# Causal polynomial attention: a denser set of denominator steps summed by DMA, and key loads two chunks ahead

## What was changed

Among the steps off the diagonal, chunks 4 to 7 now have those with key block i mod 5 equal to 1 or 3 summed by DMA (before: i mod 3 = 1 in chunks 4 to 6, i mod 4 = 2 in chunk 7); chunks 2 and 3 keep their rules. In groups after the first, the keys and values of chunks 0 to 2 are still loaded in the last chunk of the group before; those of chunk 3 follow chunk 0 of their own group, and those of chunk c from 4 on follow chunk c-2. The loads of weight slices into the ring of powers at the end wait for a sum too, where the slot's last step is one of `by_dma`.

```diff
--- before.py
+++ after.py
@@ -737,7 +737,8 @@
         wider = [st for st in diagonals if st not in chunk_end]
         AP, MASKS = len(on_act), len(wider)
         by_dma = [st for st in range(S) if st not in diagonals and
-                  (steps[st][1] % 3 == 1 if 3 <= steps[st][0] < NCH - 1 else steps[st][0] >= 2 and steps[st][1] % 4 == 2)]
+                  (steps[st][1] % 5 in (1, 3) if steps[st][0] >= 4 else steps[st][1] % 3 == 1 if steps[st][0] == 3
+                   else steps[st][0] == 2 and steps[st][1] % 4 == 2)]
         summed = [j for j in range(NCH) if any(steps[st][0] == j for st in by_dma)]
 
 
@@ -904,6 +905,9 @@
 
                 w, h = n // 2, n % 2
                 sp.wait_ge(step_used, g * S + chunk_end[NCH - 1] - BPC - 1)
+                last_in_slot = S - POWBUF // HALVES + n // HALVES
+                if last_in_slot in by_dma:
+                    wait_sum(sp, g, last_in_slot, n % HALVES)
                 sp.sem_inc(load_open, 1)
                 sp.dma_start(raw_second[n], raw_next[w][:, h * HALF_ROWS:(h + 1) * HALF_ROWS, :]).then_inc(half_loaded[w], 16)
 
@@ -934,7 +938,8 @@
             first = [(chunk_end[c - 2] + 1.5 if c > 1 else -20 + c, load_queries, c, 0) for c in range(NCH)]
             first += [(chunk_end[c - 2] + 1.6 if c > 1 else -20 + c + 0.5, load_keys, c, 0) for c in range(NCH)]
             later = [(chunk_end[c - 2] + 1.5 if c > 1 else (0.3 if c == 1 else LAST_START - S + 1.5), load_queries, c, 0) for c in range(NCH)]
-            later += [(LAST_START - S + BPC * c + BPC - 1 + WEIGH_LAG + 1.5, load_keys, c, 0) for c in range(NCH)]
+            later += [(LAST_START - S + BPC * c + BPC - 1 + WEIGH_LAG + 1.5 if c < 3 else chunk_end[max(0, c - (3 if c == 3 else 2))] + 1.6, load_keys, c, 0)
+                      for c in range(NCH)]
             later += [(at - S, stage, n, 1) for at, stage, n in after]
 
             def group(g):
```

## The program it belongs to

```python
def reference(x, w_qkv, w_out, ln_scale, ln_bias, w_gate, w_up, w_down, c, wmod):
    sa, ca, ga, sb, cb, gb = split(silu(c) @ wmod)          # ga, gb kept at least 0.25 in size
    h = layernorm(x) * (1 + ca) + sa                        # x: 1 x 4096 x 512
    q, k, v = split(h @ w_qkv)                              # 16 heads of 32
    q, k = layernorm(rope(q)), layernorm(rope(k))           # over a head, with ln_scale, ln_bias
    a = tril(einsum('bhnd,bhmd->bhnm', q, k) ** 4)
    out = einsum('bhnm,bhmd->bhnd', a / a.sum(-1), v)
    x = x + ga * (out @ w_out)
    h = layernorm(x) * (1 + cb) + sb
    h = silu(h @ w_gate) * (h @ w_up)
    h = keep_two_largest_of_four(h)                         # 2:4 sparsity
    return x + gb * (h @ w_down)
```

## Baseline

| | |
|---|---|
| timed runs | 2792.52 us median (2790.27 to 2794.59) |
| profiled execution | 2788.57 us, span 2786.8 us |
| busy share of the span | PE 98%, DVE 75%, ACT 61%, POOL 18% |
| granted clock of TensorE | 0.996 |
| sums by DMA | 264 transfers of 512 KB, 5.7 us median from issue to landing |
| queue 0, which carries the sums | 146.82 MB, its packets took 25.1% of 16 engines' span |
| denominator matmuls (L1019) | 363 to 1647 us of the span, x3552, 417.2 us busy |

### Profiler output for the unedited kernel

One profiled execution on the slowest core, in us unless ns is written; L12 is line 12 of the kernel. 1 busy time (PEld: TensorE's weight loads), 2 busy tenths in 40 slices (PEclk: granted clock), 3 DMA queues, 4 the chain that ended last, 5 costly groups with the idle time before them and its releaser, 6 DMA issues. The chain is left out here.

```text
span 2786.8 us, 59143 instructions
## 1 busy us (share of the span) xinstructions
PE 2743.4 (98%) x24144; PEld 1310.3 (47%) x24144; DVE 2080.1 (75%) x2208; ACT 1691.8 (61%) x2207; POOL 495.3 (18%) x414
## 2 busy tenths in 40 slices
PE   8999999999999999999999989999999999999999
PEld 6888733333333333333333334455545554555454
DVE  5777789998999989999999887655555555555555
ACT  5677688999898889898999964222222222222222
POOL 4888701211112101211012101000000000000000
PEclk9999999999999999999999999999999999999999
DMA  5444558879578867778568653010101010101000
GB/s 172 133 109 114 141 132 180 197 158 199 142 171 180 176 148 172 178 169 191 131 145 179 130 144 121 31 46 1 46 1 46 0 46 1 46 0 46 1 16 16
DMA packets 218803, 296.57 MB, mean 106 GB/s; under 512 B 96304, under 2 KB 145456, under 8 KB 217008
## 3 DMA queue, kind: packets, MB, share of 16 engines
q0 software_dynamic: 40320, 146.82, 25.1%
q1 hardware_dynamic: 178224, 146.09, 18.6%
HBM read 111.97 MB, written 42.20 MB: 55 GB/s over the span
## 5 line engine op out<-in xcount | busy, mean ns | idle before, releaser
L1100 ACT ACTIVATE work<-pair_ps 128x1024 f32<-128x1024 f32 (+3 forms) x1152 | 1037.6, 965 | 82.8 <-PE pair_ps L980 77.0
L1327 DVE TENSOR_TENSOR powers<-work 128x2048 f32<-128x2048 f32 x404 | 905.9, 2283 | 73.2 <-ACT work L1100 71.1
L980 PE MATMUL pair_ps<-first_q,shared 128*32 128x512 f16 (+3 forms) x9216 | 635.8, 363 | 10.6 <-ACT work L1100 5.0
L1000 PE MATMUL pair_ps<-powers,shared 128*32 128x512 f32 (+3 forms) x4608 | 554.3, 558 | 1.7 <-ACT work L1100 1.7
L980 PEld LDWEIGHTS pair_ps<-first_q,shared 128*32 128x32 f16 x9216 | 237.8, 97 | 614.9 <-issue 442.2
L1019 PE MATMUL pair_ps<-powers,ones 128*32 128x512 f32 (+3 forms) x3552 | 417.2, 546 | 0.0
L1672 ACT ACTIVATE shared<-ring,unscale 128x512 f32<-128x512 f32 x128 | 88.0, 687 | 509.1 <-PE ring L1578 509.1
L1592 PE MATMUL y_ps<-w_down,kept 128*128 128x512 f16 x1488 | 326.2, 379 | 0.0
L1749 DVE SCALAR_TENSOR_TENSOR work<-ring,unscale,shared 128x512 f32<-128x512 f32 x128 | 95.8, 748 | 288.4 <-ACT shared L1672 284.5
L1170 POOL DMA_DIRECT2D power_sum<-powers x216 | 186.4, 920 | 674.5 <-DVE powers L1327 355.3
L1592 PEld LDWEIGHTS y_ps<-w_down,kept 128*128 128x128 f16 x1488 | 145.6, 98 | 176.1 <-issue 4.0
(11 more groups left out here) (201 smaller groups left out, 3404.4 us busy)
## 6 DMA issues: line engine op xcount, KB each, us to landing
power_sum<-powers POOLq DMA_DIRECT2D x264, 512.0 KB, 5.7
shared<-qk_scr SPq DMA_DIRECT2D x128, 128.0 KB, 4.9
first_q<-qk_scr SPq DMA_DIRECT2D x128, 128.0 KB, 3.5
x_in<-in_x SPq DMA_DIRECT2D x32, 256.0 KB, 2.9
v_scr<-v_out SPq DMA_DIRECT2D x32, 256.0 KB, 2.5
qk_scr<-qk_round SPq DMA_DIRECT2D x32, 256.0 KB, 2.4
qk_scr<-qk_rest SPq DMA_DIRECT2D x32, 256.0 KB, 2.5
shared<-v_scr SPq DMA_DIRECT2D x32, 256.0 KB, 5.5
```

The source lines that it names most:

```text
L980: mm = pe.matmul(score_pair[g, u][r * D:(r + 1) * D, h, n0:], k_stack[i // BPC][:, hh, m0:m0 + D], q_stack[j % QBUF][:, hh, n0:], start=Tr ...
L1000: mm = pe.matmul(sums_pair[g, j][hh * D:(hh + 1) * D, 0, n0:], v_grp[:, i, hh * D:(hh + 1) * D], both(powers, st, POWBUF)[:, hh, n0:], sta ...
L1100: act.activation(half(squares, u, SQBUF)[:, :, n0:], score_pair[g, u][:, :, n0:], ACT.Square).then_inc(squares_ready, 1)
L1327: dve.tensor_tensor(pw[:, :, :], sq[:, :, :], sq[:, :, :], ALU.mult).then_inc(dve_powers, 1)
```

## Forecast, written ahead of the run

The prediction took TensorE to set the pace in the attention stage: 27.5 us saved, minus 9 for VectorE and 8 for waits on sums, about 10 us gained, so 2782 us, range 2766 to 2808.

## Measured

New time over old: 1.0346, so slower.

The kernel after takes 2887.95 us (median of 4 runs, 2885.38 to 2892.89) against 2792.64 before (four runs, three of them those of the table): ratio 1.0346, interval 1.0334 to 1.0359, so 95 us slower where 10 us faster was forecast. It lies in the attention stage: its chunks 5, 6 and 7 together last 96 us longer, of 100.5 us between the two profiled spans. TensorE is busy about as long as before although 256 matmul instructions are gone; the rest is waiting.

What follows compares the result with a forecast made beforehand.

Steps and rivals of the forecast that it cites:

- TensorE is the pace, and 27.5 us leave it, of which about 18.5 come through: Attention stage: 32 more summed steps each spare TensorE 0.86 us of denominator matmuls, 27.5 us in all, less 9 us.
- 9 were taken off for VectorE: Chunks 4 to 7: VectorE's limited idle time takes back 9 us of TensorE's 27.5 us; chunks 4 and 5 give about nothing.
- The moved key loads cost nothing: Attention stage: the key loads move inside the stage and cost no engine time.
- The sums just fit, at 2 us a group: End of chunk 6 or 7: chunk 6's ten sums just fit; waiting costs 2 us a group, 8 in all.
- The engine time: DMA sums: 2.65 us of all 16 engines per half, so 10.6 of every 11.2 us before any load.
- The link of the chain: Serial chain of DMA sums: it advances at about 5.8 us, from 6.4 and 5.2 us seen when it waited for DMA.
- The way to the other side, about 36 us: Chunks 4 to 7: 35 sums need 238 us against about 226; TensorE waits 9 us a group, about 2810 us; slower 0.27.
- 6.8 us for a link: Slower case, chain of sums: at near-full DMA engines it advances only every 6.8 us.

## Looking back

### Why the prediction was wrong

**The main cause of the outcome.** Two of five steps summed by DMA ask the 16 DMA engines for nearly all the time that they have, and the loads of queries, keys, values and weights come on top. A half of a step costs 2.78 us of all engines, so two steps need 11.1 of the 11.2 us in which they come; over a stretch with no load beside them the sums alone filled the engines to 96.3%. The last sum of chunks 5, 6 and 7 was therefore late in every group, and TensorE waited 60.8 us for it, VectorE 69.3 us for buffer slots whose sum had not landed. With the same matmuls and 192 sums in place of 328 the kernel took 2771.29 us, with all 328 sums at half their width 2773.04, with all of them in full 2887.95: the added DMA work cost about 117 us.

**TensorE is the pace, and 27.5 us leave it, of which about 18.5 come through.** Right in what comes through. With the matmuls taken out and fewer sums the kernel gained 21.6 us (ratio 0.9924, 0.9907 to 0.994) and, with all sums at half their width, about 20 (0.9932, 0.9915 to 0.9949). TensorE's busy time fell by 21.8 us (2743.4 to 2721.6) in the first of these, not by 27.5. So 6 to 8 us do not come through, where 9 were taken off for VectorE; that it is VectorE which takes them was not shown.

**The moved key loads cost nothing.** Right by itself: with the keys and values loaded two chunks ahead and the sums left as before the kernel took 2791.81 us, the same as before (0.9986 to 1.0006). What was not seen is that they matter once the sums are dense: without the move the denser sums took 2914.58 us, 26.6 more than with it.

**The sums just fit, at 2 us a group.** This is the step that failed: 8 us were charged for the waits on sums, and they cost 117, 29 a group. Three of its terms were wrong, and all in the same direction.

- *The engine time.* 2.65 us for a half is an average over the whole queue, with 48 plain copies and 16 weight transfers in it. A half that adds up costs 2.78 us, so the sums need 11.1 of the 11.2 us, not 10.6. And even 10.6 of 11.2, "before any load", is 95%, with no place for the loads.
- *The link of the chain.* 5.8 us is the mean of 6.4 and 5.2 us, but the first is not a link: in the kernel before, the sum of one half of a step is issued at 905.47 us and that of the other half at 911.88. GpSimd issues the halves in turn, and the lines below, second half at 900.10 and first half at 913.11, are the ones next to these two. So the sum before that of 911.88 on the same half is the one of 900.10. This link took 11.8 us, beside a load of 1 MB of weights (loads had 31.6% of the engines from 900 to 912 us). The next link of that half, up to 917.03 us, took 5.2, with no load beside it. In the kernel after it is the same: 5.2 to 6.2 us undisturbed, 9.9 and 11.6 us with loads on the same engines (57.3% for sums, 44.6% for loads).
- *The loads.* They had no term at all in the price of a link, though the chain has to pass such bursts in the late chunks of every group.

The lines of the kernel before, directly ahead of 905.47 us and directly behind 911.88 us:

```profile
900.10 0.85 POOL L1170 DMA_DIRECT2D power_sum<-powers  x1 [1.00 <-DMA power_sum<-powers]
913.11 0.86 POOL L1170 DMA_DIRECT2D power_sum<-powers  x1 [0.38 <-issue]
```

**The way to the other side, about 36 us.** The mechanism was named and its size was a third of what it is; its 6.8 us for a link lies well below the 9.9 and 11.6 us that were measured beside loads. Two more things were not in it:

- The shortage was spread over the four chunks as if a late sum could be made good in the next one. It could not. The last late sum also owns a slot in the ring of powers, so VectorE waited for it as TensorE did (they went on at 906.22 and 906.24 us, after idle times of 5.95 and 9.68 us), and the next chunk's second sum could not start before. In that case GpSimd issued the new chunk's first sum at 900.90 us and its second at 914.31, and in between, from 910.2 to 915.0 us, the DMA engines stood nearly idle, at a share of 0.02. The shortage is paid in each chunk anew: 7.1, 6.9 and 10.6 us in chunks 5, 6 and 7 of the first group.
- After the longest of these waits, 9.7 us, TensorE runs at a granted clock of 0.50 for some 4 us, and a group of eight matmuls takes 1.94 us where 1.03 is normal; after eleven of the twelve waits at least a part of the sum's matmuls is slowed like this. TensorE was busy 29.6 us longer than in the kernel with the same matmuls and fewer sums, and about 24 us of it are the halved clock, an estimate from the 48.4 us that it was busy at 0.50.

Not settled: whether the same bytes in more and shorter chains would do better. With 96.3% of the engines taken by sums alone there is little to win, but it was not tried. Nor was a ring of powers with more slots, which would let VectorE go on while the last sum of a chunk is still under way.

### What to carry to other kernels

Before moving work from a compute engine to DMA, add up the engine time of the transfers over the stretch in which they run, loads included; here 95% for one stream was already too much. Take the price from a stretch in which only that kind of transfer runs, not from the share of a queue that carries other kinds too. Where a chain of transfers ends in something that two engines need (here a total and a buffer slot), a late end is not absorbed but restarts everything behind it, so price it for every stage and add what each wait costs in TensorE's clock. A placement of loads that is worth nothing today can be worth 27 us when another stream fills the DMA engines: judge such pairs together and apart.

### What the runs showed of the hardware

An accumulating transfer of 512 KB within the core's memory took 2.78 us of all 16 engines (the mean of the 64 that the change adds). A plain copy of the same size within the same memory, the first transfer of a chunk, took half of that: two of them were alone in their queue from 1137 to 1143 us of the kernel before and took 0.451 x 6 / 2 = 1.35 us each (packets, MB, share of 16 engines):

```profile
q0 software_dynamic: 288, 1.05, 45.1%
```

Beside loads an accumulating transfer took about as much of the engines, 0.573 x 20 us for 2.24 MB or 2.68 us for 512 KB: more load on the engines made it wait, not cost more. With half the bytes, 256 KB, in packets of 1 KB in place of 4 KB, a transfer took 1.73 us on average over its queue against 2.68, about 65%, and the issue of an accumulating one on GpSimd is longer, 1.19 us against 0.86.
